# Two graph attention layers on 8 cores: P's low part turned by DMA, work of the heads on GpSimd, ScalarE and VectorE dealt out anew

## The chip, the cores and the metric

One Trainium2 chip; the program runs on all 8 cores, one batch element on each, with nothing sent between them. The metric is the device time in microseconds of the slowest core.

## The reference

For each batch element (2048 nodes, 256 channels, `adj` a 0/1 matrix shared by all):

```python
h1, h2, h3 = x @ W1, x @ W2, x @ W3
e = leaky_relu(h1 @ h2.T, 0.2); e = where(adj > 0, e, -1e12)
x1 = layernorm(x + relu(softmax(e) @ h3))
q = (x1 @ W).reshape(N, 4, 64)                      # 4 heads
e = leaky(e_src[i] + e_dst[j], 0.2), masked by adj  # q @ a[:64], q @ a[64:]
out = layernorm(x1 + elu(softmax(e) @ q))
```

## The kernel before, in words

**First layer ("dense")**, `build_dense`: 16 row tiles t of 128 nodes. `make_e` writes the logits of a tile in four banks of 512 columns (L353, three f16 products per bank and channel half, in place of one in f32). VectorE's `mask` (L676) adds the edge bias and takes the bank's maximum, writing f32 `probs`, which has two slots; `leaky` (L702, VectorE) and one `exponentials` over 2048 columns (L523, ScalarE) make P in f32. TensorE's `turn_p` turns P in f32 through PSUM (L388, 16 blocks of 128x128 per tile); `high_pT` (L531, ScalarE) rounds each turned bank to f16, and `low_pT` (L709, VectorE) makes the rest, PSUM less `pT_hi`. `make_pv` then has three products per block (L403 to L405). The program of a tile stands in one loop over t on each engine, written by hand: TensorE makes the logits of tile t+1 between turning and multiplying tile t. Beside this run the residual, layer norm and `make_q` of tile t-1 (L415, L425), `linked` (L511, ScalarE: edges of the turned adjacency as fp8), `make_bias` (L655, VectorE), every second tile `make_y` (L336), and from tile 10 on the first steps of the second layer (`near_step`, `near_cut`). SyncE loads adj and turned adj, 512 KB at a time, four a tile. `scale_w` (L773 to L783, VectorE) stands at the end of tile 0's part and waits for GpSimd's inverse norm (L288, then L291).

**Second layer ("heads")**, `build_heads`: 4 heads of 16 blocks j, numbered n = 16h + j. A "step" (L1166, ScalarE, relu with a huge scale over `s_all`, which shares its memory with `probs`) says where the logit is positive; a "cut" (two VectorE instructions on int32 words, L1267 and L1269) makes from it two fp8 masks of block n, in a ring of 20. TensorE sums the masks with `v`, the weighed values in a high and a low f16 part (L1085, 64 products a block); the eight tiles of half 0 of a head come first over all j, then those of half 1. `weigh` (L1298) makes `values` and `low_part` (L1304) the low part, both VectorE; `high_part` (L1196) is ScalarE's. When a half is summed, VectorE takes it (`scale_low`, `combine`, `invert`, `mix`), ScalarE makes the exponential (`grow`, L1202), and VectorE adds both parts of the elu to x (`add_grown` L1352, `add_positive` L1359). The last half is summed in groups of tiles, `GROUPS`, so that its layer norm and stores can follow group by group; `early_moments` (L1366) are the moments of the three older heads. GpSimd has the inverse deviations only (L1256).

Of the kernel before, what the change touches and what calls it, by code (L numbers as in the profile page):

```python
# [19 lines left out]
P = 128  # L20
# [21 lines left out]
PT_RING = 3  # L42
EDGE_BITS = 0x40404040
# [4 lines left out]
NEAR_STEPS = {10: (0, 1), 11: (2, 3), 12: (4, 5, 6), 13: (7, 8), 14: (9,), 15: (10, 11, 12), 16: (13, 14)}  # L48
NEAR_CUTS = {14: (0, 1), 15: (2, 3, 4, 5)}
# [7 lines left out]
def build_dense(nc, sems, st, s_first, edge_rows, xT, x, adj, adj_turned, w1T, w2T, W3, W, a):  # L57
# [16 lines left out]
    with ExitStack() as ctx:  # L74
# [16 lines left out]
        pT_lo = sb("pT_lo", [P, PT_RING, BANK], F16)  # L91
# [26 lines left out]
        y_lo = sb("y_lo", [P, 2, KC, YN], F16)  # L118

# [10 lines left out]
        pT_ps = ps("pT_ps", [P, 2, BANK])  # L130
        out_ps = ps("out_ps", [P, BANK])
# [7 lines left out]
        x_loaded = sem("x_loaded")  # L139
# [31 lines left out]
        pT_lo_full = sem("pT_lo_full")  # L171
# [42 lines left out]
        def sync_program(sp):  # L214
# [17 lines left out]
            def load_turned_edges(j, half):  # L232
                n = 2 * j + half
                if n > 1:
                    sp.wait_ge(linked_full, n - 1)
                sp.dma_start(adjT_in[:, half], adj_turned[j * P:(j + 1) * P, half * EDGE_HALF:(half + 1) * EDGE_HALF]
                             ).then_inc(adjT_loaded[half], 16)

            def spread_s(part):

                first, last = S_PARTS[part]
                into = st.s_near[:] if part == 0 else probs[:, (NT - 2) % 2, first * P:last * P]
                sp.wait_ge(s_part_full, part + 1)
                sp.dma_start(s_first[first:last, :], st.s_rows[0:last - first, :]).then_inc(s_part_stored, 16)
                sp.wait_ge(s_part_stored, 16 * (part + 1))
                if part == 1:
                    sp.wait_ge(pT_turned, NB * (NT - 1))
# [3 lines left out]
            for t in range(1, NT):  # L251
                for half in range(2):
                    load_edges(t, half)
                for half in range(2):
                    load_turned_edges(t - 1, half)
                if t == 1:
                    sp.dma_start(x_all[:], x.rearrange("(t p) c -> p t c", p=P)).then_inc(x_loaded, 16)
                if t == S_PART_AT[0] + 2:
                    spread_s(0)
            load_turned_edges(NT - 1, 0)  # L260
            spread_s(1)
            load_turned_edges(NT - 1, 1)
# [46 lines left out]
        def tensor_program(pe):  # L309
# [68 lines left out]
            def turn_p(t, c):  # L378
                n = NB * t + c
                if c == 0:  # L380
                    pe.wait_ge(probs_full, t + 1)
                if n == 0:
                    pe.wait_ge(ident_ready, 1)
                if n >= 2:
                    pe.wait_ge(pT_lo_full, n - 1)
# [1200 lines left out]
```

## Time and profile before

| | us |
|---|---|
| median of 3 runs (lowest, highest) | 416.32 (415.99, 416.69) |
| the profiled execution's own time | 417.22 |
| its span, slowest core | 415.4 |
| spans of all cores | 408.6 to 415.4 |
| granted TensorE clock, mean of a core | 0.989 to 0.996 |

| engine, slowest core | busy us | share |
|---|---|---|
| TensorE matmul | 390.7 | 94% |
| VectorE | 341.8 | 82% |
| ScalarE | 276.7 | 67% |
| GpSimd | 31.8 | 8% |

The span is that of the first to the last instruction of the core; the time of the execution is 1.8 us more. An engine's busy share is a mean over stages: up to 60 us the start, to 254 us the tiles of the first layer, to 265.7 us the passage, to 406.9 us the heads' sums, then the end.

### The profile page before, as it was taken

The numbers are of one execution on the slowest core, as the hardware profiler recorded it, in microseconds if no ns is written. First come the engines' busy times: TensorE is split into PE (matmuls) and PEld (weight loads), VectorE is DVE, ScalarE is ACT, GpSimd is POOL, SyncE is SP. The second block draws the span as 40 slices with busy tenths as digits, with TensorE's granted clock in tenths as the row PEclk, the third lists the DMA queues.
The fourth block names the chain that finished last, engine by engine and source line by source line (L and its number), as shares of the span: only waits on it lengthen the run. The fifth ranks groups of instructions, "written<-read, shape, count | busy, mean of one in ns | idle before, by whom it ended". The sixth has DMA issues, their size and how long they took to land.

```text
span 415.4 us, 14055 instructions; the slowest of 8 cores (408.6 to 415.4 us)
## 1 busy us (share of the span) xinstructions
PE 390.7 (94%) x6189; PEld 328.3 (79%) x6189; DVE 341.8 (82%) x835; ACT 276.7 (67%) x318; POOL 31.8 (8%) x49
## 2 busy tenths in 40 slices
PE   8899989999999999979999989899897999999991
PEld 8756667678667776756787679899897999999991
DVE  2499698778887887758888878999988999978985
ACT  2525454655465646547776668799999999999153
POOL 0300000100110011001001111000000000000021
PEclk9999999999999999999999999899999999999997
DMA  7779556345643563474536312302002000000024
GB/s 193 219 171 301 130 159 204 72 147 189 200 126 90 194 204 82 173 200 105 164 140 204 105 35 75 106 5 105 5 3 89 18 5 3 6 3 5 3 68 141
DMA packets 16968, 46.17 MB, mean 111 GB/s; under 512 B 1597, under 2 KB 6922, under 8 KB 16522
## 3 DMA queue, kind: packets, MB, share of 16 engines
q1 hardware_dynamic: 16906, 45.27, 36.4%
q8 instruction: 48, 0.79, 0.8%
q14 instruction: 14, 0.11, 0.1%
HBM read 43.12 MB, written 2.14 MB: 109 GB/s over the span
## 4 chain that ended last, share of the span: by engine, by line
PE 40%; ACT 28%; DVE 14%; issue 9%; DMA 6%; POOL 1%; SPq 1%; POOLq 0%; DVEq 0%; ACTq 0%
ACT masks L1166 23%; PE e_ps L353 14%; PE out_ps L403 6%; PE out_ps L405 5%; PE out_ps L404 5%; PE pT_ps L388 5%; DMA probs<-xT 3%; PE x_ps L425 2%; DMA s_near<-s_first 2%; PE y_ps L336 2%; DVE probs L676 1%; ACT v L1196 1%; DVE pT_lo L709 1%; ACT grown L1202 1%; DVE masks L1267 1%
## 5 line engine op out<-in xcount | busy, mean ns | idle before, releaser
L1085 PE MATMUL acc<-v,masks 128*128 128x65 f16 x4096 | 136.4, 194 | 4.8 <-DVE masks L1269 3.4
L1085 PEld LDWEIGHTS acc<-v,masks 128*128 128x128 fp8e4 x4096 | 135.4, 98 | 5.8 <-DVE masks L1269 4.1
L1166 ACT ACTIVATE masks<-probs,d_huge 128x2048 fp8e4<-128x2048 f32 (+1 forms) x64 | 108.5, 1773 | 0.0
L531 ACT ACTIVATE pT_hi<-pT_ps 128x512 f16<-128x512 f32 x64 | 38.2, 597 | 69.9 <-PE pT_ps L388 69.7
L403 PE MATMUL out_ps<-h_hi,pT_hi 128*128 128x257 f16 x256 | 70.6, 276 | 5.0 <-DVE pT_lo L709 5.0
L405 PE MATMUL out_ps<-h_hi,pT_lo 128*128 128x257 f16 x256 | 69.9, 273 | 0.0
L404 PE MATMUL out_ps<-h_lo,pT_hi 128*128 128x256 f16 x256 | 69.5, 271 | 0.0
L676 DVE CUSTOM_DVE_ANT_0 probs<-e_ps,edge_bias 128x512 f32<-128x512 f32 x64 | 43.6, 683 | 12.7 <-PE e_ps L353 12.7
L709 DVE TENSOR_TENSOR pT_lo<-pT_ps,pT_hi 128x512 f16<-128x512 f32 x64 | 43.8, 685 | 9.9 <-ACT pT_hi L531 9.9
L1267 DVE SCALAR_TENSOR_TENSOR masks<-masks,adjT 128x512 int32<-128x512 int32 (+1 forms) x80 | 46.2, 578 | 6.9 <-ACT masks L1166 6.9
L353 PE MATMUL e_ps<-xT_hi,y_hi 128*128 128x512 f16 x128 | 48.5, 379 | 0.8 <-DVE bankmax L676 0.8
L353 PE MATMUL e_ps<-xT_lo,y_hi 128*128 128x512 f16 x128 | 48.5, 379 | 0.0
L353 PE MATMUL e_ps<-xT_hi,y_lo 128*128 128x512 f16 x128 | 48.5, 379 | 0.0
L1269 DVE TENSOR_TENSOR masks<-masks,adjT 128x512 int32<-128x512 int32 (+1 forms) x80 | 46.3, 579 | 0.0
L702 DVE SCALAR_TENSOR_TENSOR probs<-probs 128x1024 f32<-128x1024 f32 x32 | 38.9, 1216 | 0.0
L388 PE MATMUL pT_ps<-ident,probs 128*128 128x128 f32 x256 | 38.4, 273 | 0.4 <-ACT probs L523 0.4
L388 PEld LDWEIGHTS pT_ps<-ident,probs 128*128 128x128 f32 x256 | 30.8, 141 | 7.2 <-ACT probs L523 1.2
L523 ACT ACTIVATE probs<-probs,shift 128x2048 f32<-128x2048 f32 x16 | 32.0, 2002 | 6.2 <-DVE probs L702 6.1
L403 PEld LDWEIGHTS out_ps<-h_hi,pT_hi 128*128 128x128 f16 x256 | 24.8, 97 | 11.7 <-DVE pT_lo L709 6.8
L511 ACT ACTIVATE adjT<-adjT_in 128x1024 fp8e4<-128x1024 int32 x32 | 33.5, 1046 | 0.0
L404 PEld LDWEIGHTS out_ps<-h_lo,pT_hi 128*128 128x128 f16 x256 | 25.3, 99 | 4.2
L405 PEld LDWEIGHTS out_ps<-h_hi,pT_lo 128*128 128x128 f16 x256 | 24.7, 97 | 3.6
(146 smaller groups left out, 499.3 us busy)
## 6 DMA issues: line engine op xcount, KB each, us to landing
adj_in<-adj SPq DMA_DIRECT2D x32, 512.0 KB, 7.9
adjT_in<-adj_turned SPq DMA_DIRECT2D x32, 512.0 KB, 6.0
probs<-s_rows SPq DMA_DIRECT2D x3, 1024.0 KB, 5.3
probs<-xT SPq DMA_DIRECT2D x4, 512.0 KB, 11.1
x_all<-x SPq DMA_DIRECT2D x1, 2048.0 KB, 21.1
out<-x_all SPq DMA_DIRECT2D x16, 128.0 KB, 1.9
q<-w SPq DMA_DIRECT2D x2, 256.0 KB, 8.6
s_near<-s_first SPq DMA_DIRECT2D x1, 512.0 KB, 7.2
```

Of the source, the lines that this page charges most:

```text
L353: ins = nc.tensor.matmul(e_ps[:, n % E_RING, :], y[:, slot, k, row:row + P], xt[:, bank, k, :], start=(i == 0), stop=(i == 3 * KC - 1))
L388: ins = nc.tensor.transpose(pT_ps[:, c % 2, m * P:(m + 1) * P], probs[:, t % 2, j * P:(j + 1) * P], ident[:])
L403: nc.tensor.matmul(out_ps[:, 0:C + 1], w_hi, h3_hi[:, j, :], start=(j == 0), stop=False)
L404: nc.tensor.matmul(out_ps[:, 0:C], w_hi, h3_lo[:, j, :], start=False, stop=False)
L405: ins = nc.tensor.matmul(out_ps[:, 0:C + 1], w_lo, h3_hi[:, j, :], start=False, stop=(j == NT - 1))
L676: nc.vector.tensor_tensor_reduce(out=probs[:, t % 2, cols], in0=e_ps[:, n % E_RING, :], in1=edge_bias[:, cols], scale=1.0, scalar=-3e38, o ...
L702: nc.vector.scalar_tensor_tensor(out=probs[:, t % 2, cols], in0=probs[:, t % 2, cols], scalar=ALPHA, in1=probs[:, t % 2, cols], op0=ALU.mu ...
L709: nc.vector.tensor_tensor(pT_lo[:, n % PT_RING, :], pT_ps[:, c % 2, :], pT_hi[:, n % PT_RING, :], ALU.subtract).then_inc(pT_lo_full, 1)
L1085: ins = nc.tensor.matmul(into, weights, v[:, h % 2, j, m, l], start=(first and unit == m == l == 0), stop=True, skip_group_check=True)
L1166: nc.scalar.activation(masks[:, slot(NT * h + j), 0, cols], s_row, ACT.Relu, bias=d_huge[:, h, j:j + 1], scale=HUGE, saturate=False).then_ ...
L1267: nc.vector.scalar_tensor_tensor(out=mask_words[:, slot(NT * h + j), 1, words], in0=at, scalar=EDGE_BITS, in1=edges, op0=ALU.bitwise_xor, ...
L1269: nc.vector.tensor_tensor(at, at, edges, ALU.bitwise_and).then_inc(full, 1)
```

## The change

First layer. `probs[:, 0]` holds P in f32 and `probs[:, 1]` its two f16 parts, so P has one slot where it had two. The leaky relu goes from VectorE to ScalarE (Prelu, two halves; the row maximum's too), the exponential is taken in two halves. VectorE splits P before it is turned (`split_high`, `split_low`). TensorE turns only the high part, in f16; the low part is turned by DMA, 128x1024 at a time, from SyncE's queue (`turn_low`). `make_pv` becomes `make_pv_high` for each bank and `make_pv_low` for each half row, at the end of a tile. SyncE's order is new; x is loaded in four quarters. `scale_w` moves within tile 0, and its two large instructions go to ScalarE.

```diff
-            for t in range(1, NT):
-                for half in range(2):
-                    load_edges(t, half)
-                for half in range(2):
-                    load_turned_edges(t - 1, half)
-                if t == 1:
-                    sp.dma_start(x_all[:], x.rearrange("(t p) c -> p t c", p=P)).then_inc(x_loaded, 16)
...
+            def turn_low(t, half):
+                n = 2 * t + half
+                sp.wait_ge(p_lo_full, n + 1)
+                if n >= LOW_RING:
+                    sp.wait_ge(pv_made, n - LOW_RING + 1)
+                sp.dma_start_transpose(pT_lo[:, n % LOW_RING], p_lo[:, half * N // 2:(half + 1) * N // 2]
+                                       ).then_inc(pT_lo_full[half], 16)
...
-                    ins = nc.tensor.transpose(pT_ps[:, c % 2, m * P:(m + 1) * P], probs[:, t % 2, j * P:(j + 1) * P], ident[:])
+                    ins = nc.tensor.transpose(pT16_ps[:, c % 2, m * P:(m + 1) * P], p_hi[:, j * P:(j + 1) * P], ident16[:])
...
+            def make_pv_low(t, half):
+                pe.wait_ge(pT_lo_full[half], 16 * (t + 1))
+                for m in range(NT // 2):
+                    j = half * NT // 2 + m
+                    ins = nc.tensor.matmul(out_ps[:, 0:C + 1], pT_lo[:, (2 * t + half) % LOW_RING, m, :], h3_hi[:, j, :],
+                                           start=False, stop=(j == NT - 1))
                 ins.then_inc(pv_made, 1)
...
+            def leaky(t, half):
+                cols = slice(half * N // 2, (half + 1) * N // 2)
+                act.wait_ge(masked_full, NB * t + (half + 1) * NB // 2)
+                nc.scalar.activation(p_f32[:, cols], p_f32[:, cols], ACT.Prelu, alpha=ALPHA).then_inc(leaky_full, 1)
...
-                if bank == 0 and t >= 2:
-                    dve.wait_ge(pT_turned, NB * (t - 1))
+                    if t > 0:
+                        dve.wait_ge(p_lo_full, 2 * t - 1 + bank // (NB // 2))
...
-                nc.vector.tensor_tensor(pT_lo[:, n % PT_RING, :], pT_ps[:, c % 2, :], pT_hi[:, n % PT_RING, :],
-                                        ALU.subtract).then_inc(pT_lo_full, 1)
+            def split_high(t, half):
+                cols = slice(half * N // 2, (half + 1) * N // 2)
+                dve.wait_ge(probs_full, 2 * t + half + 1)
+                if t > 0:
+                    dve.wait_ge(pT_turned, NB * (t - 1) + (half + 1) * NB // 2)
+                nc.vector.tensor_copy(p_hi[:, cols], p_f32[:, cols]).then_inc(p_hi_full, 1)
+
+            def split_low(t, half):
+                cols = slice(half * N // 2, (half + 1) * N // 2)
+                dve.wait_ge(p_hi_full, 2 * t + half + 1)
+                if t > 0:
+                    dve.wait_ge(pT_lo_full[half], 16 * t)
+                nc.vector.tensor_tensor(p_lo[:, cols], p_f32[:, cols], p_hi[:, cols], ALU.subtract).then_inc(p_lo_full, 1)
```

Heads. GpSimd makes `values` of blocks 3 to 15 of head 0 and of heads 1 to 3, their high part (a DMA of its own queue that casts) and low part, and both additions of the elu for the six halves before the last whole one. VectorE makes six of the 48 whole steps itself. The passage between the layers has another order; the first three blocks are summed with the high part first.

```diff
+        OWN_STEPS = (21, 26, 36, 43, 50, 56)
...
-        GROUPS = (slice(0, 2), slice(2, 4), slice(4, 6), slice(6, 7), slice(7, 8))
+        GROUPS = (slice(0, 3), slice(3, 6), slice(6, 8))
...
+            def high_part(h):
+                pool.wait_ge(weighed_full, len(FIRST) - 1 + h)
+                if h >= 2:
+                    pool.wait_ge(acc_made, 4 * (h - 1))
+                nc.gpsimd.dma_start(v[:, h % 2, 0], values[:]).then_inc(v_hi_landed, 16)
...
+            def add_elu(k):
...
+                nc.gpsimd.tensor_scalar(grown[:, own], grown[:, own], 1.0, None, ALU.min).then_inc(under_one, 1)
+                nc.gpsimd.tensor_scalar(mixed[:, own], mixed[:, own], 0.0, None, ALU.max).then_inc(positive_full, 1)
...
+            def own_step(n):
...
+                nc.vector.tensor_scalar(masks[:, slot(n), 0], s_all[:, h % 2], minus_d[:, h, j:j + 1], 2.0,
+                                        ALU.is_ge, ALU.mult, saturate=False).then_inc(own_step_full, 1)
...
-            early_moments(slice(0, NT))
+            early_moments(slice(0, HALF))
```

TensorE, one tile of the first layer, from the product of a turned bank on. Before (the three products alternate; L388 turns a bank in f32):

```order
L405 MATMUL out_ps<-h_hi,pT_lo 128x257
L403 MATMUL out_ps<-h_hi,pT_hi 128x257
L404 MATMUL out_ps<-h_lo,pT_hi 128x256
L405 MATMUL out_ps<-h_hi,pT_lo 128x257
L388 MATMUL pT_ps<-ident,probs 128x128 x4
```

Of the change:

```order
L439 MATMUL out_ps<-h_hi,pT_hi 128x257
L440 MATMUL out_ps<-h_lo,pT_hi 128x256
L447 MATMUL out_ps<-h_hi,pT_lo 128x257 x16
L392 MATMUL e_ps<-xT_hi,y_hi 128x512
L392 MATMUL e_ps<-xT_lo,y_hi 128x512
```

The sixteen products with the low part have gone behind all those with the high part, to the end of the tile; their number is the same, and so is that of the turned blocks.

SyncE's queue in the first tiles, where loads stood alone. Of the change (L226 adj, L244 turned adj, L252 the low part, L272 x):

```order
L226 DMA adj_in<-adj 128x1024 x2
L272 DMA x_all<-x 128x4x256
L226 DMA adj_in<-adj 128x1024 x2
L252 DMA_TRANSPOSE pT_lo<-probs 128x8x128 x2
L244 DMA adjT_in<-adj_turned 128x1024
L226 DMA adj_in<-adj 128x1024 x2
L252 DMA_TRANSPOSE pT_lo<-probs 128x8x128
L244 DMA adjT_in<-adj_turned 128x1024
L252 DMA_TRANSPOSE pT_lo<-probs 128x8x128
```

Each half of P's low part stands behind loads of the same tile; x stands as a quarter, where it was one load of 2048 KB.

GpSimd, from the last sum of q on. Before:

```order
L302 TENSOR_TENSOR q_sum<-q_sum,q 128x260
L1256 TENSOR_TENSOR hrstd<-hvareps,minus_half 128x8
```

Of the change, to the second elu sum:

```order
L341 TENSOR_TENSOR q_sum<-q_sum,q 128x260
L1347 TENSOR_TENSOR values<-q,factor 128x780
L1347 TENSOR_TENSOR values<-q,factor 128x910
L1347 TENSOR_TENSOR values<-q,factor 128x2080
L1355 DMA v<-values 128x2080
L1359 TENSOR_TENSOR v<-values,v 128x2080
L1347 TENSOR_TENSOR values<-q,factor 128x2080
L1367 TENSOR_SCALAR grown<-grown 128x512
L1368 TENSOR_SCALAR mixed<-mixed 128x512
L1370 TENSOR_TENSOR x_all<-grown,x_all 128x8x64
L1374 TENSOR_TENSOR x_all<-mixed,x_all 128x8x64
```

Where GpSimd had nothing in the heads, 35 instructions stand now, in this order and pattern.

## Rows read from the trace of the kernel before

**Rows 1.** The page's busy line, slowest core.
```profile
PE 390.7 (94%) x6189; PEld 328.3 (79%) x6189; DVE 341.8 (82%) x835; ACT 276.7 (67%) x318; POOL 31.8 (8%) x49
```
**Rows 2.** Spans of two cores.
```profile
core 2: 415.4 us, clock 0.989
...
core 7: 408.6 us, clock 0.996
```
**Rows 3.** Busy time of PE, PEld, DVE, ACT, POOL; clock; DMA share, GB/s.
```profile
90.00:120.00 30.00, 30.00 (x216) 21.83 (x215) 23.76 (x59) 16.03 (x27) 3.30 (x5) 1.00 0.48 142
```
**Rows 4.** Chain of waits, first layer: start, us, what.
```profile
104.28 2.59 PE e_ps L353 x12
...
117.47 2.59 PE e_ps L353 x12
...
131.98 2.59 PE e_ps L353 x12
```
**Rows 5.** Timeline of weight loads, core 2: start, us, what.
```profile
111.39 0.47 PEld L388 LDWEIGHTS pT_ps<-ident,probs 128*128 128x128 f32 x4
...
254.04 3.33 PEld L313 LDWEIGHTS pT_ps<-ident 128*128 128x128 bf16 x58
```
**Rows 6.** Page, costliest groups: busy us, mean ns, idle before.
```profile
L709 DVE TENSOR_TENSOR pT_lo<-pT_ps,pT_hi 128x512 f16<-128x512 f32 x64 | 43.8, 685 | 9.9 <-ACT pT_hi L531 9.9
...
L702 DVE SCALAR_TENSOR_TENSOR probs<-probs 128x1024 f32<-128x1024 f32 x32 | 38.9, 1216 | 0.0
```
**Rows 7.** Page, DMA issues: count, KB each, us to landing.
```profile
adj_in<-adj SPq DMA_DIRECT2D x32, 512.0 KB, 7.9
```
**Rows 8.** Inverse norm and the next VectorE work, timeline, core 2.
```profile
48.29 0.59 POOL L291 TENSOR_TENSOR scale<-square_sum,minus_half 128x1 f32<-128x1 f32 x1 [14.05 <-issue]
...
50.85 0.16 DVE L716 RECIPROCAL rden<-out_ps 128x1 f32<-128x1 f32 x1
```
**Rows 9.** The same two, core 7.
```profile
41.55 0.59 POOL L291 TENSOR_TENSOR scale<-square_sum,minus_half 128x1 f32<-128x1 f32 x1 [13.99 <-issue]
...
46.48 0.16 DVE L716 RECIPROCAL rden<-out_ps 128x1 f32<-128x1 f32 x1
```
**Rows 10.** TensorE's waits, whole span: total, times, longest.
```profile
PE out_ps L403 <- DVE pT_lo L709: 5.0, 5, 2.4
PE acc L1085 <- DVE masks L1269: 3.4, 6, 0.7
```
**Rows 11.** GpSimd beside VectorE near 19 us: timeline, then line L655.
```profile
18.86 2.13 POOL L284 TENSOR_TENSOR xT_lo<-probs,xT_hi 128x1024 f16<-128x1024 f32 x1
...
L655 DVE TENSOR_SCALAR edge_bias<-adj_in x32: 680/685/1896, 19.6 to 229.6; 128x1024 bf16<-128x1024 int32 x32
```
**Rows 12.** GpSimd's sum of q, alone and beside a cut, timeline.
```profile
118.44 0.73 POOL L302 TENSOR_TENSOR q_sum<-q_sum,q 128x260 f32<-128x260 f32 x1 [9.48 <-ACT q L552]
...
253.54 1.01 POOL L302 TENSOR_TENSOR q_sum<-q_sum,q 128x260 f32<-128x260 f32 x1 [4.26 <-ACT q L552]
253.54 0.42 DVE L1269 TENSOR_TENSOR masks<-masks,adjT 128x256 int32<-128x256 int32 x1
```
**Rows 13.** The heads' weight loads: first, an unbroken run, and the last.
```profile
265.71 15.85 PEld L1085 LDWEIGHTS acc<-v,masks 128*128 128x128 fp8e4 x484
...
301.27 12.30 PEld L1085 LDWEIGHTS acc<-v,masks 128*128 128x128 fp8e4 x384
...
406.82 0.13 PEld L1089 LDWEIGHTS acc<-mean_v,edgeless_row 128*128 128x128 fp8e4 x2
```
**Rows 14.** ScalarE's whole steps and VectorE's end, timeline.
```profile
291.25 17.13 ACT L1166 ACTIVATE masks<-probs,d_huge 128x2048 fp8e4<-128x2048 f32 x9
...
386.72 4.25 DVE L1366 BATCH_NORM_STATS2 hstats<-x_all 128x6 f32<-128x192 f32 x16
```
**Rows 15.** VectorE, one cut of 2048 columns, timeline.
```profile
295.51 0.69 DVE L1267 SCALAR_TENSOR_TENSOR masks<-masks,adjT 128x512 int32<-128x512 int32 x1
296.11 0.69 DVE L1269 TENSOR_TENSOR masks<-masks,adjT 128x512 int32<-128x512 int32 x1
```

More of the change, by code:

```diff
@@ L170, in build_dense @@
         pT_hi_full = sem("pT_hi_full")
-        pT_lo_full = sem("pT_lo_full")
+        p_hi_full = sem("p_hi_full")
+        p_lo_full = sem("p_lo_full")
+        pT_lo_full = [sem(f"pT_lo_full{half}") for half in range(2)]
+        pv_high_made = sem("pv_high_made")
         pv_made = sem("pv_made")
@@ L260, in sync_program, with load_x @@
-            load_turned_edges(NT - 1, 0)
+            def load_x(quarter):
+                tiles = slice(quarter * NT // 4, (quarter + 1) * NT // 4)
+                sp.dma_start(x_all[:, tiles], x[tiles.start * P:tiles.stop * P].rearrange("(t p) c -> p t c", p=P)
+                             ).then_inc(x_loaded[quarter], 16)
+            load_turned_edges(0)
+            load_turned_edges(1)
+            for half in range(2):
+                load_edges(1, half)
+            load_x(0)
+            for half in range(2):
+                load_edges(2, half)
@@ new lines, in sync_program @@
+            for half in range(2):
+                turn_low(0, half)
+            for t in range(NT - 1):
+                if t == S_PART_AT[0]:
+                    store_s(0)
+                load_turned_edges(2 * t + 2)
+                if t == S_PART_AT[0]:
+                    spread_s(0)
+                if t + 3 < NT:
+                    for half in range(2):
+                        load_edges(t + 3, half)
+                turn_low(t + 1, 0)
+                if t < NT - 2:
+                    load_turned_edges(2 * t + 3)
+                turn_low(t + 1, 1)
+                if t < 3:
+                    load_x(t + 1)
@@ L576, in scalar_program @@
                 high_h3(unit)
+            leaky(0, 0)
+            leaky(0, 1)
+            leaky_maximum(0)
             high_h3(6)
-            exponentials(0)
+            exponentials(0, 0)
+            exponentials(0, 1)
             high_h3(7)
-            for t in range(NT):
-                more = t + 1 < NT
-                if more:
-                    if t > 0:
-                        relu(t - 1)
-                    high_pT(t, 0)
-                else:
-                    high_pT(t, 0)
+            for t in range(NT - 1):
+                if t > 0:
@@ L819, in vector_program @@
             low_h3(6)
+            for half in range(2):
+                split_high(0, half)
+                split_low(0, half)
             for t in range(NT - 1):
@@ L1017, in build_heads, with owned @@
         TAKEN_AT = (13, 22, 31, 41, 48, 56)
-        WEIGHED_AT, HIGH_AT, LOW_AT = (31, 39), (33, 42), (34, 44)
+        def owned(n):
+            return sum(own < n for own in OWN_STEPS)
         def of_piece(k):
@@ L1083, in sum_tile @@
                     weights = masks[:, slot(n), m, t * P:(t + 1) * P]
-                    for l in range(2):
-                        ins = nc.tensor.matmul(into, weights, v[:, h % 2, j, m, l], start=(first and unit == m == l == 0),
+                    for l in parts:
+                        ins = nc.tensor.matmul(into, weights, v[:, h % 2, l, j, m], start=(first and unit == m == l == 0),
                                                stop=True, skip_group_check=True)
@@ L1478, in vector_program @@
                 mix(k)
-                make_offset(g, before)
+                if g > 0:
+                    make_offset(g, before)
                 add_grown(k)
```

448 lines of the change are left out of this document (256 added, 192 removed).

## The prediction

> **What bounds the kernel now.** I read the busy line first: TensorE is busy 94% of the span, VectorE 82%, ScalarE 67%, GpSimd 8% [rows 1]. Then the windows: between 90 and 120 us TensorE is busy for 30.00 of 30 us at clock 1.00, VectorE for 23.76, ScalarE for 16.03, the DMA engines for 0.48 [rows 3]. The chain of waits says the same: a tile takes 13.19 us, or 14.51 with the y block (104.28 to 117.47 to 131.98), all of it TensorE's [rows 4]. So in the first layer only fewer or shorter TensorE instructions shorten a tile, as long as the others keep up in 12 to 13 us. In the heads the sums run from 265.71 to 406.95, 141.2 us [rows 13]. An unbroken run starts 384 products in 12.30 us, 0.032 each [rows 13]; 4096 of them and 128 for rows without edges would take 135.3, so TensorE idles 5.9 us there, 3.4 of it waiting for masks [rows 10]. ScalarE, which makes a step in 17.13 / 9 = 1.90 us [rows 14], against 64 products = 2.05, is what keeps masks late. The end, from 406.95 to 415.4, is VectorE's, which comes late because all sixteen early moments, 4.25 us, stand ahead of it at 386.72 [rows 14].
>
> **First layer, TensorE.** Four f32 blocks are turned in 0.47 us [rows 5], the end of the last one in it, so 0.110 to 0.117 each, and I take the lower; the 58 products of 128 columns in 16-bit that keep the engine warm take 3.33, 0.057 each [rows 5]. Turning in f16 is nearest to the latter: 16 tiles x 16 blocks x (0.110 - 0.057) = 13.6 us off TensorE. The ends of this term are 0 (a turned 16-bit block costs what an f32 one costs) and 13.6. The products with P are as many as before. A tile should take 12.3 or 13.7 us.
>
> **First layer, the others.** A tile is 13.85 us on average, so ScalarE works 16.03 / 30 x 13.85 = 7.4 us in it and VectorE 11.0 [rows 3]. ScalarE gets two Prelu of 1024 columns, near 1.0 each by half of a step's 1.90 [rows 14], and a third small one, near 0.2: 9.6, and some 12 in the tiles with two near steps. VectorE loses two leaky of 1.22 and four low parts of 0.685, 5.2 in all [rows 6], and gets two casts near 0.69 (L655's median for 1024 columns [rows 11]) and two differences near 1.22: 3.8. It has 9.6. Both fit in 13. But P has one slot now: mask, Prelu, maximum, shift, exponential and split follow each other between VectorE and ScalarE, and in the near tiles this round of some 12 us has no slack to TensorE's 12.3. I allow 2 us of new stalls in all (0 to 6). Before, TensorE waited five times for the low part from VectorE, 5.0 us, 2.4 at once [rows 10]; those waits go with their cause, save 1.1 that belongs to the start: -3.9. Net -1.9.
>
> **The low part by DMA.** No row shows a turning DMA. Its data are due late: the halves are ready some 7 and 8 us after the last logits of their tile and are used 17 and 18 us after them, so 10 us hide each. SyncE's queue puts each behind two 512 KB loads, which land in 7.9 us [rows 7], and that is hidden too. What must hold is throughput: loads take 0.48 of the engines [rows 3], 6.2 us of a tile, which leaves 6.7 us for two halves, 3.4 each. By bytes half of a 512 KB load is 4.0 at most, since that figure has the queue ahead of it in it; lower ends of 1 us a half cost nothing. I cost it at nothing; the other end is a rival.
> The Trainium skill (DMA: Bandwidth & Descriptors, "Latency and other measured facts") gives DMA_TRANSPOSE 261 GB/s. By that a half of 256 KB would be an estimated 1.0 us, and the term zero; no run here shows it yet.
>
> **The start.** On core 2 the inverse norm comes at 48.29 us and VectorE's next tile begins at 50.85; on core 7 it comes at 41.55, before VectorE asks for it, and the tile begins at 46.48 [rows 8, 9]. That 4.4 us is most of what sets core 2 off from core 7, 415.4 against 408.6 [rows 2]. GpSimd's 14 us before it are issue time under a full DMA queue with 2048 KB of x in it. The change cuts those to 512 KB and gives turned adj a place where the queue was empty; it also asks for the norm earlier, at some 40 us. I take -4.4 (the norm in time on all cores); the other end is +3, if it still comes at 48. Core 7 gains nothing here: it is the check below.
>
> **The passage** loses a cast and brings the factors ahead of the late s: -1.0 (0 to -2).
>
> **The heads.** ScalarE loses six steps of 1.90 and three high parts near 1.9, 17 us [rows 14]: it no longer sets the pace. VectorE loses values, low parts and elu sums, some 22 us, and gets six steps near 1.3. If nothing else happens, the 5.9 us of idle TensorE go. But GpSimd's work is at VectorE's cost. A two-input GpSimd instruction of 1024 elements takes 2.13 us and one of 260 takes 0.73 [rows 11, 12]: 1.83 ns an element, so 2080 take 4.06, 512 take 1.19. While one ran to 20.99, VectorE's edge bias, begun at 19.6, took 1.896 in place of 0.685: it waited for GpSimd's end [rows 11]. And q's sum took 1.01 in place of 0.73 where it began together with half of a cut, 0.42, which lost nothing [rows 12]. So VectorE's cuts hold GpSimd off, and GpSimd holds off VectorE's fast one-input instructions, such as the own steps; whether a cut that comes second waits too, no row shows.
> Up to the values of the last head GpSimd needs 1.7 + 1.9 + 6 x 4.06 + 4 x 3.9 (elu) = 43.6 us; VectorE's instructions of the contending kinds, 20 half cuts near 0.65, 45 whole ones of 1.20, from start to start [rows 15], 4 for head 0's values, 5 own steps of 1.3, take 78. Together 121.6; TensorE reaches the last head after 3 x 33.8 = 101.4 us. If every microsecond excluded the other, the values would come 20 us late; if none did, never. The two rows show waiting one way each and part of an instruction without access, so I take 8 us of TensorE waiting for values or masks: heads +2.1 against before (from -5.9 to +14).
> The Trainium skill (GPSIMD Engine Reference, "Key points") says that GpSimd shares its SBUF interfaces with VectorE, with contention from instructions "in a 2-port perf mode or with two SBUF inputs". Both rows agree with it for the cases they show; taken to the full it is the second rival.
>
> **The end.** Half of the early moments, 2.1 us, move off the way, and three groups have fewer small instructions than five: from the last product on, chain and store make 6.5 in place of 8.45: -2.0.
>
> **Sum** for the profiled execution: -13.6 - 1.9 - 4.4 - 1.0 + 2.1 - 2.0 = -20.8, so 417.2 - 20.8 = 396.4; the median of the runs is 0.9 below the profiled one: **395.5**. Core 7 by the same terms without the start and with 1 us less of old waits comes to 408.6 - 15.4 = 393.2 span, 395.0 time: the cores draw level.
>
> **Rivals.**
> 1. No contention that matters: GpSimd's work falls in the gaps, heads -5.9: 387.5. For it: values have a whole head of time. Against it: both collisions in rows 11 and 12. 0.17.
> 2. Full exclusion: heads +14: 407.5. For it: edge bias waited to the end of GpSimd's instruction. In the trace TensorE would wait before heads 1 to 3 for `v`. 0.22.
> 3. The turning DMA doesn't keep pace, and the whole first layer runs at its rate: place, TensorE before the low products of every tile. Each us beyond 3.4 a half costs 30 us over 15 tiles; slower than before from 4.1 us a half on; at 5 it is 395.5 + 48 = 443. For it: no row shows the operation, and it moves 2-byte elements. Against it: 10 us of cover and half the DMA time free. 0.13.
> 4. The f16 turning is no shorter than the f32 one, so the change does not do what it is meant to do on TensorE: 409. Against it: 0.057 a block of the warm-up row. 0.05.
> My forecast has 0.43, with a range of its own from 391 to 401.
>
> **Numbers.** Forecast and rivals 1, 2 and 4 lie between 386 and 411 and hold 0.87, less some for mishaps of two at once; the third is left out. What a measurement of this kernel can tell from no change is about 0.2%, 0.8 us. Faster by more: 0.43 + 0.17 + 0.22 + 0.05, less 0.02 = 0.85; within: 0.02; slower: 0.13.
>
> **What would show it.** Right: L425's blocks start 0.057 apart and tiles 12.3 and 13.7; no wait of L447 for the DMA; the inverse norm before 40 us; cores within 3 us of each other; waits of L1085-like sums for values made by GpSimd, near 8 us; GpSimd's 2080 elements well over 4.06. Wrong: TensorE waiting in every tile, on the DMA or on P's halves, or waits in the heads beyond 15 us or under 2.

## The result and the profile after

| | before | changed |
|---|---|---|
| median, us | 416.15 | 421.84 |
| lowest | 415.98 | 420.31 |
| ratio, 95% interval | | 1.0122 (1.0088 to 1.0156) |
| profiled execution, span | 415.4 | 418.5 |

A median has in it the executions that fell in a slower state of the chip, of the changed kernel one of four, at 442.44 us, and a ratio leaves them out.

The change makes the kernel 1.2% slower. I had forecast 395.5 us, 5% faster. Four stages, read for core 2 from the first logits to the last instruction, say where it went:

| us, core 2 | before | changed | difference | forecast |
|---|---|---|---|---|
| first logits to last product with P | 233.7 | 219.6 | -14.1 | -19.9 |
| passage to the heads' first sum | 11.5 | 10.8 | -0.7 | -1.0 |
| the heads' sums | 141.2 | 159.3 | +18.1 | +2.1 |
| last product to the end | 8.4 | 7.0 | -1.4 | -2.0 |

The first logits come 0.7 us earlier on this core, so its span grows by 1.2. Core 7 wins 8.7 us in the first layer and loses 16.2 in the heads (141.8 to 158.0); the heads of the other six cores go the same way. Three cores of the changed kernel, span and mean clock, against [rows 2]:

```profile
core 0: 418.5 us, clock 0.966
...
core 2: 416.6 us, clock 0.974
...
core 7: 416.3 us, clock 0.972
```

All cores now lie between 415.2 and 418.5, where they lay between 408.6 and 415.4.

**First layer.** The chain of waits of the changed kernel on core 0 (start, us, what), against [rows 4]:

```profile
88.45 2.59 PE e_ps L392 x12
...
102.12 2.59 PE e_ps L392 x12
...
114.66 2.59 PE e_ps L392 x12
```

A tile takes 13.67 us with the y block and 12.54 without, where it took 14.51 and 13.19. Counted from start to start, four f16 blocks are turned in 0.23 us, and four f32 ones took 0.43 to 0.44. TensorE's timeline before, core 2:

```profile
111.50 0.60 PE L388 MATMUL pT_ps<-ident,probs 128*128 128x128 f32 x4
111.93 0.27 PE L415 MATMUL x_ps<-ident,x_all 128*128 128x128 f32 x1
```

And changed, core 0:

```profile
104.54 0.39 PE L425 MATMUL pT_ps<-ident,probs 128*128 128x128 f16 x4
104.77 0.38 PE L392 MATMUL e_ps<-xT_hi,y_hi 128*128 128x512 f16 x1
```

The windows of core 2 in the first layer and in the worst of the heads (columns as in rows 3):

```profile
90.00:120.00 30.00, 30.00 (x238) 21.78 (x237) 24.19 (x60) 21.90 (x37) 3.51 (x5) 1.00 0.94 228
...
300.00:322.00 22.00, 12.09 (x256) 11.53 (x253) 19.26 (x15) 16.16 (x9) 14.82 (x6) 0.69 0.14 49
```

In the first row TensorE is still busy without a gap; the DMA engines have gone from 0.48 [rows 3] to 0.94. In the second, TensorE works for 12.09 us of 22, at a mean granted clock of 0.69, while VectorE is busy for 19.26 with 15 instructions. Fifteen in 19 us is the thing to stop at: an instruction takes 1.28 us on average there. TensorE's waits in the first layer and in the heads, core 2 (total, times, longest):

```profile
PE x_ps L458 <- DVE x_all L814: 2.2, 4, 1.3
PE e_ps L392 <- DVE bankmax L751: 1.8, 1, 1.8
...
PE acc L1166 <- DVE masks L1406: 18.0, 12, 4.5
```

The 18.0 us stand against 3.4 before [rows 10]. What VectorE did meanwhile, in its timeline:

```profile
301.24 0.69 DVE L1404 SCALAR_TENSOR_TENSOR masks<-masks,adjT 128x512 int32<-128x512 int32 x1
301.85 1.09 DVE L1406 TENSOR_TENSOR masks<-masks,adjT 128x512 int32<-128x512 int32 x1
302.87 0.68 DVE L1404 SCALAR_TENSOR_TENSOR masks<-masks,adjT 128x512 int32<-128x512 int32 x1
303.47 1.76 DVE L1406 TENSOR_TENSOR masks<-masks,adjT 128x512 int32<-128x512 int32 x1
305.15 1.75 DVE L1404 SCALAR_TENSOR_TENSOR masks<-masks,adjT 128x512 int32<-128x512 int32 x1
306.83 4.61 DVE L1406 TENSOR_TENSOR masks<-masks,adjT 128x512 int32<-128x512 int32 x1
311.37 4.22 DVE L1404 SCALAR_TENSOR_TENSOR masks<-masks,adjT 128x512 int32<-128x512 int32 x1
315.51 0.68 DVE L1406 TENSOR_TENSOR masks<-masks,adjT 128x512 int32<-128x512 int32 x1
```

And GpSimd in the same stretch:

```profile
301.65 1.64 POOL L1368 TENSOR_SCALAR mixed<-mixed 128x512 f32<-128x512 f32 x1
303.26 1.43 POOL L1370 TENSOR_TENSOR x_all<-grown,x_all 128x512 f32<-128x512 f32 x1
304.83 1.53 POOL L1374 TENSOR_TENSOR x_all<-mixed,x_all 128x512 f32<-128x512 f32 x1
306.32 4.57 POOL L1359 TENSOR_TENSOR v<-values,v 128x2080 f16<-128x2080 f32 x1
310.98 4.07 POOL L1347 TENSOR_TENSOR values<-q,factor 128x2080 f32<-128x2080 f32 x1
```

Read the two side by side. The sum L1370 runs to 304.69; the half cut that began at 303.47 ends at 305.23, 0.54 us later. L1359 runs to 310.89 and the half cut begun beside it ends at 311.44, 0.55 later; L1347 to 315.05 and its cut to 315.59. So in each case a half cut that met a GpSimd instruction with two inputs did its work only when that one had ended. Between 303.5 and 315.6 VectorE finished four halves that take 0.6 us each. L1374, which ends at 306.36, gives a fourth case (the cut ends at 306.90).
The Trainium skill (SBUF — State Buffer, "SBUF: two separate sides") calls the pair of ports that the two engines share an exclusive lock: of an instruction of VectorE with two SBUF inputs and one of GpSimd that reads SBUF, the first to start has it for its whole length. The trace agrees here, with 0.54 or 0.55 us from GpSimd's end to the cut's end four times in a row; run 5 has cases that differ from it.

The price over all heads is in the grouped lines, core 2 (busy us, mean ns):

```profile
L1404 DVE SCALAR_TENSOR_TENSOR masks<-masks,adjT 128x512 int32<-128x512 int32 x48 | 47.0, 979 | 2.8 <-ACT masks L1260 2.5
L1406 DVE TENSOR_TENSOR masks<-masks,adjT 128x512 int32<-128x512 int32 x48 | 43.9, 915 | 0.0
```

96 halves of 0.685 would be 65.8 us; they took 90.9. With the half-size cuts (22.4 us for 20 pairs, 16.8 in the experiment where GpSimd is idle) and one `mean_v` instruction of 3.85 in place of 0.43, VectorE lost some 34 us to GpSimd in the heads. The work it was rid of had taken it 24: 14 us for six instructions of 2.32 (values and low part), 2.1 for values of the first head, 8.2 for twelve elu sums of 0.69. And it got six own steps, 8.3 us.

### The profile page after: what moved, and what is told of

Its sections match the earlier page's. It is cut to its first block, busy times and chain, and to the rows that moved or that the text cites. A ratio compares the mean times of both kernels' runs of the same rounds, so it can differ in the third digit from the quotient of the medians.

```text
span 418.5 us, 14255 instructions; the slowest of 8 cores (415.2 to 418.5 us)
## 1 busy us (share of the span) xinstructions
PE 378.9 (91%) x6189; PEld 314.1 (75%) x6189; DVE 350.8 (84%) x757; ACT 290.9 (70%) x372; POOL 111.7 (27%) x82
## 4 chain that ended last, share of the span: by engine, by line
PE 44%; DVE 32%; issue 11%; ACT 8%; DMA 3%; POOL 1%; SPq 1%; POOLq 0%; DVEq 0%; ACTq 0%
PE e_ps L392 15%; DVE masks L1406 10%; DVE masks L1404 9%; PE out_ps L447 5%; PE out_ps L439 5%; ACT masks L1260 5%; PE out_ps L440 5%; PE acc L1166 4%; DMA probs<-xT 3%; PE pT_ps L425 3%; PE x_ps L468 3%; DVE masks L1435 2%; PE y_ps L375 2%; DVE sums L1484 1%; DVE sums L1476 1%
## 5 line engine op out<-in xcount | busy, mean ns | idle before, releaser
L1260 ACT ACTIVATE masks<-probs,d_huge 128x2048 fp8e4<-128x2048 f32 (+1 forms) x58 | 97.0, 1752 | 0.4 <-PE acc L1166 0.4
L1404 DVE SCALAR_TENSOR_TENSOR masks<-masks,adjT 128x512 int32<-128x512 int32 (+1 forms) x80 | 62.6, 782 | 2.8 <-ACT masks L1260 2.5
L1406 DVE TENSOR_TENSOR masks<-masks,adjT 128x512 int32<-128x512 int32 (+1 forms) x80 | 60.7, 759 | 0.0
L593 ACT ACTIVATE pT_hi<-pT_ps 128x512 f16<-128x512 f16 x64 | 37.9, 592 | 8.8 <-PE pT_ps L425 8.7
L780 DVE TENSOR_TENSOR probs<-probs 128x1024 f16<-128x1024 f32 x32 | 39.2, 1225 | 1.1
L585 ACT ACTIVATE probs<-probs,shift 128x1024 f32<-128x1024 f32 x32 | 35.0, 1151 | 2.1 <-DVE shift L765 2.1
L341 POOL TENSOR_TENSOR q_sum<-q_sum,q 128x260 f32<-128x260 f32 x14 | 13.6, 968 | 80.9 <-ACT q L614 80.9
L573 ACT ACTIVATE probs<-probs 128x1024 f32<-128x1024 f32 x32 | 33.6, 1054 | 1.3 <-DVE bankmax L751 1.3
L773 DVE CAST probs<-probs 128x1024 f16<-128x1024 f32 x32 | 28.0, 874 | 4.5 <-ACT probs L585 4.4
L447 PE MATMUL out_ps<-h_hi,pT_lo 128*128 128x257 f16 x256 | 31.6, 274 | 0.0
```

The lines of the kernel that those rows point to most:

```text
L447: ins = nc.tensor.matmul(out_ps[:, 0:C + 1], pT_lo[:, (2 * t + half) % LOW_RING, m, :], h3_hi[:, j, :], start=False, stop=(j == NT - 1))
L585: nc.scalar.activation(p_f32[:, cols], p_f32[:, cols], ACT.Exp, bias=shift[:, t % 2:t % 2 + 1]).then_inc(probs_full, 1)
L593: nc.scalar.activation(pT_hi[:, n % PT_RING, :], pT16_ps[:, c % 2, 0:BANK], ACT.Copy).then_inc(pT_hi_full, 1)
L780: nc.vector.tensor_tensor(p_lo[:, cols], p_f32[:, cols], p_hi[:, cols], ALU.subtract).then_inc(p_lo_full, 1)
L1260: nc.scalar.activation(masks[:, slot(NT * h + j), 0, cols], s_row, ACT.Relu, bias=d_huge[:, h, j:j + 1], scale=HUGE, saturate=False).then_ ...
L1404: nc.vector.scalar_tensor_tensor(out=mask_words[:, slot(NT * h + j), 1, words], in0=at, scalar=EDGE_BITS, in1=edges, op0=ALU.bitwise_xor, ...
```

## The experiments

**Theory A**: a GpSimd instruction with two SBUF inputs takes its whole time from VectorE's cuts, so the heads' loss is GpSimd's. **Theory B**: the loss is that of the six own steps and their order. **Theory C**: the values reach TensorE late over GpSimd's queue and its DMA. All kernels are the changed one with the edit named, and "kernel 4" is that of run 4; ratios are to the kernel before on the same chip, with 95% intervals.

**1. Values back.** `weigh` and `low_part` of heads 1 to 3 and of the first head's two large groups go to VectorE, `high_part` to ScalarE, at their old places.

```diff
-            weigh(1, slice(0, NT))
-            high_part(1)
-            low_part(1)
...
+                if n in (NT, 33, 42):
+                    high_part({NT: 1, 33: 2, 42: 3}[n])
...
+                if n in (7, 31, 39):
...
+                    weigh(v_of, slice(0, NT), values[:], weighed_full)
```

> Values and their low part go back to VectorE, the high part to ScalarE; the elu sums stay on GpSimd. Theory A (a GpSimd instruction with two SBUF inputs takes its whole time from VectorE's cuts): 6 x 4.07 + 3.6 us of such instructions go, VectorE gets 18 us of its own; the stretch with low part and values between 306 and 316 us loses its long cuts (4.61 and 4.22 us), no cut longer than about 1.8 us is left. Heads near 150 us in place of 159, time near 411. Theory B (the loss is that of VectorE's own steps and of their order, GpSimd does no harm): heads stay at 157 to 161, time 418 to 423. Theory C (the values come late to TensorE over GpSimd's queue and its DMA): heads near 142, time 403.

Measured 414.74 us, ratio 0.993 (0.9907 to 0.9954); heads 151.1 to 151.5 us on all cores. No cut is over 1.77 us. Core 2, the same group as above:

```profile
L1399 DVE SCALAR_TENSOR_TENSOR masks<-masks,adjT 128x512 int32<-128x512 int32 x48 | 40.1, 836 | 3.5 <-ACT masks L1260 3.3
```

The heads are as A has them to 1.5 us (near 150 expected), the time is 3.7 us over what I gave (on this chip the kernel before takes 417.72). B expected no gain and C all of it; neither is the sole cause.

**2. Elu back.** The GpSimd part of the sums goes, VectorE has its two fused instructions at n = first + 6 and first + 7 again.

```diff
-            add_elu(0)
...
+                    if n == first + 6:
+                        add_grown(k)
+                    if n == first + 7:
+                        add_positive(k)
```

> Both elu additions go back to VectorE at the places that they had before the change; GpSimd keeps values, low part and the casting DMA. Theory A: 12 GpSimd instructions of 1.45 us with two inputs and 12 of one input go, VectorE gets 12 x 0.69 = 8.3 us back; it wins some 12 us; the cuts of 1.1 and 1.76 us vanish, the two of over 4 us stay beside low part and values. Heads near 148, time near 410. Theory B: heads 157 to 161, time 418 to 423. Theory C: the same as B, or worse.

Measured 411.59 us, 0.9859 (0.9832 to 0.9886); heads 147.3 to 149.8. The two cuts of over 4 us are still there (longest 4.64), those of 1.76 are gone.

**3. Both back, own steps kept.** The two edits together.

> Values and elu both back on VectorE and ScalarE, GpSimd idle in the heads; VectorE's six own steps stay. Theory A: every whole cut takes 1.20 us again, heads 139 to 143 us, time 401 to 404. Theory B: VectorE has 22 us more to do and keeps its own steps, so heads 160 or more, time 420 or more. Theory C: heads near 142 as well; it is E1 that tells A from C.

Measured 403.87 us, 0.9679 (0.9648 to 0.971); heads 141.3 to 142.5. The cuts on core 2:

```profile
L1395 DVE TENSOR_TENSOR masks<-masks,adjT 128x512 int32<-128x512 int32 x48 | 32.9, 685 | 0.0
L1393 DVE SCALAR_TENSOR_TENSOR masks<-masks,adjT 128x512 int32<-128x512 int32 x48 | 32.8, 684 | 4.2 <-ACT masks L1260 4.0
```

All 96 halves take 0.685 again, though VectorE has more of its own to do than in the changed kernel. On core 2 the values' return shortens the heads by 7.8 us (159.3 to 151.5), that of the elu by 12.0 (to 147.3), both by 16.9 (to 142.4), which is 2.9 less than the sum. The slowdown is GpSimd's; B is refuted, since its own steps are still in.

**4. No own steps either.**

```diff
-        OWN_STEPS = (21, 26, 36, 43, 50, 56)
+        OWN_STEPS = ()
```

> As the run before, and all 48 whole steps on ScalarE again: the heads nearly as before the change, under the new first layer. Both theories: heads 141 to 143 as before the change, time 402 to 404. It prices the own steps: against the run before, A says that they are worth 0 to -3 us where GpSimd is idle, B that they cost 10 or more.

Measured 403.55 us, 0.9663 (0.9627 to 0.9699); heads 140.2 to 141.1. The interval overlaps that of run 3: with GpSimd quiet, the own steps are worth nothing that the times can tell, and the heads are 1.1 to 1.4 us shorter without them. They took 11 us off ScalarE and put 7.6 on VectorE, which was as full: from 262 to 380 us of core 2 it is busy for 107.0 us without them, ScalarE for 109.3.

**5. Which GpSimd instructions hold VectorE.** In kernel 4, seven GpSimd instructions in the last head, on memory no longer used; the output is not touched by them.

```diff
+            forms = (
+                (45, lambda: nc.gpsimd.tensor_tensor(flat[:, 0:1040], flat[:, 0:1040], flat[:, 1040:2080], ALU.add)),
+                (48, lambda: nc.gpsimd.tensor_scalar(flat[:, 1040:2080], flat[:, 1040:2080], 1.0, None, ALU.max)),
...
+            for i, (n, form) in enumerate(forms):
+                pool.wait_ge(mask_full, n - NT + 1)
```

> The kernel of the run before (GpSimd idle in the heads, no own steps), and in the last head seven GpSimd instructions of one kind each on 1040 elements (one on 512 or so of 2 bytes), on memory that is no longer used, each started at a given cut. Theory A: those with two SBUF inputs (f32 add, f16 subtract, f32 product) hold VectorE's cuts for their whole time, about 2.0 us each: a cut half of 2.0 to 2.7 us in place of 0.685. Those with one input or none (max with a constant, cast, memset) hold it for at most 0.4 us in all. Rival A2 (any GpSimd instruction holds VectorE while it runs): all seven lengthen a cut by their own time.

GpSimd's timeline on core 2:

```profile
339.59 2.71 POOL L1388 TENSOR_TENSOR values<-values 128x1040 f32<-128x1040 f32 x1 [91.00 <-DVE masks L1412]
345.94 3.23 POOL L1389 TENSOR_SCALAR values<-values 128x1040 f32<-128x1040 f32 x1 [3.65 <-DVE masks L1412]
351.09 3.91 POOL L1390 CAST values<-values 128x1040 f16<-128x1040 f32 x1 [1.93 <-DVE masks L1412]
355.13 0.97 POOL L1391 MEMSET values<- 128x1040 f32 x1
357.55 3.21 POOL L1392 TENSOR_SCALAR values<-values 128x1040 f16<-128x1040 f16 x1 [1.46 <-DVE masks L1412]
362.02 1.92 POOL L1393 TENSOR_TENSOR values<-values 128x1040 f16<-128x1040 f16 x1 [1.25 <-DVE masks L1412]
367.58 4.77 POOL L1394 TENSOR_TENSOR values<-values 128x1040 f32<-128x1040 f32 x1 [3.65 <-DVE masks L1412]
```

And VectorE's, where a row is longer than its kind and where it isn't:

```profile
339.96 2.88 DVE L1412 TENSOR_TENSOR masks<-masks,adjT 128x512 int32<-128x512 int32 x1
...
348.46 0.68 DVE L1410 SCALAR_TENSOR_TENSOR masks<-masks,adjT 128x512 int32<-128x512 int32 x1
...
354.28 1.27 DVE L1410 SCALAR_TENSOR_TENSOR masks<-masks,adjT 128x512 int32<-128x512 int32 x1 [0.18 <-ACT masks L1260]
...
358.06 1.46 DVE L1410 SCALAR_TENSOR_TENSOR masks<-masks,adjT 128x512 int32<-128x512 int32 x1
...
363.34 0.56 DVE L1482 TENSOR_TENSOR sums<-acc,s_more 128x390 f32<-128x390 f32 x1 [1.41 <-PE acc L1170]
...
369.89 0.69 DVE L1412 TENSOR_TENSOR masks<-masks,adjT 128x512 int32<-128x512 int32 x1
370.76 2.15 DVE L1410 SCALAR_TENSOR_TENSOR masks<-masks,adjT 128x512 int32<-128x512 int32 x1 [0.18 <-ACT masks L1260]
```

The f32 sum holds a half cut to its end (342.30, the cut ends at 342.84). The maximum with a constant in f32 runs 3.23 us, and the half cut that begins in it, at 348.46, takes 0.68. The cast and the f16 maximum each lengthen one half cut, by 0.6 and 0.8 us, more than the 0.4 I had given; the memset none beyond that. The one beside the cast ends at 355.55, again 0.55 us after the cast's end, so the cast did hold it, and spared only the four halves that ran on before that one without a pause. So A2 is refuted by the f32 maximum, A holds for two inputs in f32, and for one input it was too mild, with one case of each kind. The f16 subtraction met a VectorE sum whose first input is in PSUM, which took its usual 0.56. The last row shows the other side: VectorE had a run of two-input instructions under way when the f32 product was issued at 367.58; the four half cuts up to 369.89 were not held, GpSimd's instruction became 4.77 us long, and only the half cut after VectorE's next pause, 0.18 us, waited for its end at 372.35. In the changed kernel the sum at 303.26 got in between two halves without any pause. So either engine can be the one that waits; what decides it is left open. The f32 maximum reads SBUF and started first, and the f32 product started ahead of the cuts that kept it out: by the rule of the Trainium skill (SBUF — State Buffer, "SBUF: two separate sides") both should have held VectorE, and here the measurement decides.

**6. The high part by DMA, nothing else of GpSimd.** Kernel 4, with `high_part` as the changed kernel has it and the low part two blocks later.

```diff
-                if n in (NT, 33, 42):
-                    high_part({NT: 1, 33: 2, 42: 3}[n])
+            for h in range(1, H):
+                high_part(h)
```

> As the kernel with all heads' work on VectorE and ScalarE and no own steps, but the high part of heads 1 to 3 is again cast by the DMA of GpSimd's queue, which has no arithmetic. If the DMA itself does VectorE no harm (theory A), ScalarE is rid of 3 x 1.96 us and the heads take 0 to 3 us less than 140 to 141, time 400 to 403.5; no cut is longer than 0.8 us. If the DMA or its issue blocks VectorE (theory C's remainder), cuts beside it are longer by the 0.6 us of its issue or more, and the time is 403 to 406.

Measured 399.49 us, 0.961 (0.9548 to 0.9673), the lowest time of all; heads 138.0 us on four cores (136.3 to 139.5). The cuts are at 0.685. C's remainder is refuted.

**7. Turned twice.** Kernel 4, with two turnings for each half.

```diff
+                sp.dma_start_transpose(pT_lo[:, n % LOW_RING], p_lo[:, half * N // 2:(half + 1) * N // 2]
+                                       ).then_inc(turned_once, 16)
+                sp.wait_ge(turned_once, 16 * (n + 1))
```

> Each half of P's low part is turned twice, one after the other into the same place, so its path takes about twice as long (median 4.4 us from issue to landing, so some 3 us more, and SyncE's queue stands still for it twice a tile). Between the low part's making and its first product lie 8.1 to 12.1 us, 5.3 in the last tile. If the cover is what I took it for, the time stays within 3 us of the kernel without it, 402 to 407, with a wait in the last tile. If the turning DMA was near its limit (my rival), every tile waits, 3 us or more each, 440 or more.

Measured 485.87 us, 1.1659 (1.1624 to 1.1695), 80 us over what my own reading gave; what I had named as the sign of the rival, 440 or more with waits in the tiles, is what came. TensorE's waits between 60 and 250 us, core 2:

```profile
PE out_ps L451 <- DMA pT_lo<-probs: 49.9, 14, 7.3
```

I had added 3 us to one path. But each turning takes 4.1 us from issue to landing (median of 64), and with only one outstanding, four of them are 16.4 us of SyncE's queue in a tile of 13.1, and the loads stand behind them. The run says that the queue has no room for a second serial round. It does not say how near the engines are to their limit, for which the share of 0.94 asked; run 12 does.

**8. Five groups at the end.** Kernel 4 with the groups of before and one tile normalised by VectorE.

```diff
-        GROUPS = (slice(0, 3), slice(3, 6), slice(6, 8))
+        GROUPS = (slice(0, 2), slice(2, 4), slice(4, 6), slice(6, 7), slice(7, 8))
```

> As the kernel with all heads' work on VectorE and ScalarE and no own steps, but the last half is summed in the five groups of before and only the last tile is normalised by VectorE. From the last product to the end 7.1 to 7.9 us become 8.0 to 8.5 if the groups are the gain of the end, and stay if it is the early moments alone; the sums' own length changes by under 1 us.

Measured 406.0 us, 0.9741 (0.9708 to 0.9774). From the last product to the end 11.0 to 11.7 us, 4 us more, where I had given 1. Each group is a chain over VectorE, ScalarE and GpSimd of some 3 us (its first instructions start at 386.49, 389.44, 392.76, 395.24 on core 2), and five of them no longer fit beside the sums once half of the moments stand there too. That prices five groups with split moments, and not five groups alone: the kernel before had five groups too, with all moments ahead of them, and its end was 8.4 us.

**9 to 11. On one chip.** Run 9 is kernel 6 with `OWN_STEPS = (26, 43, 56)`; run 10 is kernel 4 once more; run 11 is kernel 6 with all sixteen early moments ahead of the last whole half.

```diff
-            early_moments(slice(0, HALF))
+            early_moments(slice(0, NT))
...
-            early_moments(slice(HALF, NT))
```

> As the kernel with all heads' work on VectorE and ScalarE and the high part by DMA, and three of the six own steps (blocks 26, 43, 56) on VectorE again. If VectorE is what sets the masks' pace once GpSimd is quiet (it is busy without a gap), three more instructions of 1.27 us cost 0 to +4 us; if ScalarE still does, they give 0 to -3 us.

> The kernel with all heads' work on VectorE and ScalarE and no own steps once more, now on the same chip as the one with the high part by DMA, to price that DMA: theory A says 2 to 4 us slower than the kernels of this call with it, heads 140 to 141 against 138; if the difference seen so far is one of chips, they are within 1 us.

> As the kernel with the high part by DMA, but all sixteen early moments stand ahead of the last whole half, as before the change, with the three groups kept. From the last product to the end 7.1 us: if the split of the moments is what shortened the end, it grows by 1 to 2.1 us; if the groups alone did, it stays within 0.5 us.

Run 9: 400.93 us, 0.9647 (0.9617 to 0.9677), heads 137.8 to 140.6. Run 10: 402.06, 0.967 (0.9649 to 0.969), heads 140.2 to 140.9 but for one core. Run 11: 401.45, 0.9662 (0.9635 to 0.9689), heads mostly 138, the end 8.2 to 8.9 us in place of 7.1. So three own steps are again worth nothing that can be told. The casting DMA takes 2 us off the heads in the traces, as expected. The times don't settle it: run 10 is 0.6 and 1.1 us slower than the two kernels with that DMA, each of which differs by one more edit, where I had given 2 to 4, and the intervals overlap. With three groups, the split of the moments gives 1.1 to 1.8 us at the end, within what was expected.

**12. A burden on the DMA engines.** Kernel 6, and behind each turned half a copy of 512 KB that nobody waits for.

```diff
+                sp.dma_start(st.burden[n * P:(n + 1) * P], adj[t * P:(t + 1) * P, half * EDGE_HALF:(half + 1) * EDGE_HALF]
+                             ).then_inc(burdened, 16)
```

> As the kernel with the high part by DMA, and behind each turned half SyncE's queue copies 512 KB of adj to a place in memory that nobody reads; nothing waits for it. The DMA engines are busy for 0.88 of the stretch from 60 to 210 us, where they were for 0.51 before the change. If that share is real occupation, two more copies a tile, 1.7 us each by the loads, don't fit: 11.1 + 3.3 = 14.4 us against a tile of 13.1, so TensorE waits for P's low part, and the time is 15 to 60 us longer. If the turning holds the engines without needing them, the time stays within 3 us.

Measured 443.14 us, 1.0561 (1.0534 to 1.0587), by the ratios some 40 us over kernel 6. Core 2, window of 60 to 210 us, then TensorE's first wait of the whole span:

```profile
60.00:210.00 150.00, 125.69 (x925) 86.87 (x925) 98.30 (x222) 86.75 (x142) 13.59 (x18) 0.96 1.05 234
```

```profile
PE out_ps L450 <- DMA pT_lo<-probs: 22.2, 14, 4.1
```

The profile counts the engines as full (1.05), and TensorE waits for the low part in nearly every tile, so the turning leaves no room for two more copies. The copies cost more than I gave: a tile takes 16.8 us here, 17.6 us of engines by the share, which leaves an estimated 3 us for each copy, not 1.7. They stand in SyncE's queue as the turnings do, and the run does not tell a full queue from full engines by itself; it is the share of 1.05 that speaks for the engines.

## Why the prediction was wrong

**The step that failed is the heads' contention, +8 us where it was +24.** I had both collisions in [rows 11, 12] and had worked out that full exclusion asks for 121.6 us where TensorE needs 101.4. Then I took 8 us and not 20, because "The two rows show waiting one way each". The timeline and run 5 show a half cut that comes second waiting to the end, the case that no row of before had. From the -5.9 us of a perfect ring the heads went to +18.1, past my end of +14. Runs 1 to 3 give it back, 16.9 us of it. Rival 2, which had 0.22, had the mechanism, and its price was still low: VectorE lost some 34 us, not the 20 by which I had the values late. My price was that of late values; what came late was the masks, 18.0 us of TensorE's waits, and they have no whole head of time to spare as the values have. **In this case GpSimd's work was not merely no help, it cost VectorE more than doing it itself**: 2080 elements take GpSimd 4.07 us, all of it VectorE's when they meet, and VectorE 2.32 by itself.

**The turning** was right in mechanism and size: 0.0575 us a block against 0.1095, so 13.3 us where I had 13.6; the y tile shortened by 0.84, 16 times the difference. Rival 4 is out.

**New stalls and old waits were mis-sized.** The first layer gave 5.8 us less than its terms on core 2 and on core 7 alike (8.7 where 14.5 was due there). For the old waits on the low part I had 3.9 us, and 2.9 on core 7; TensorE's waits on core 7, before:

```profile
PE out_ps L403 <- DVE pT_lo L709: 1.2, 2, 1.0
```

So by the sum the new stalls there are 5.8 us (-8.7 = -13.3 - 1.2 + 5.8), where I had allowed 2 with an end of 6. The first three tiles lost some 3 us of it, in them the one wait for the mask of tile 1 (1.5 us, 1.8 on core 2), which stands until P's one slot is split. The tiles without the y block shortened by 0.65 in place of 0.84, since the weight load of x1's turning waits some 0.15 us for VectorE in most of them. The waits' rows of core 2 name 4.9 us (x1's turning 2.2, mostly in tile 1 and in the last ones, the mask 1.8, `gat` 0.9). VectorE's casts took 0.87 us where I had 0.69; what that did to the stalls is not shown.

**The start** came out by luck. Core 2 won 5.4 us more than core 7 in the first layer, as the terms had it (19.9 against 14.5), but not where I had put it. I had read the 4.4 us between the two cores as the wait for the inverse norm. VectorE's timeline on core 2 before has that wait in the brackets:

```profile
48.91 0.15 DVE L773 TENSOR_SCALAR scale<-scale 128x1 f32<-128x1 f32 x1 [0.74 <-POOL scale L291]
```

And changed:

```profile
41.28 0.15 DVE L843 TENSOR_SCALAR scale<-scale 128x1 f32<-128x1 f32 x1 [1.85 <-POOL scale L330]
```

It was 0.7 us and is 1.9 now. The norm does come earlier, at 40.66 us on core 2 (34.8 to 43.0 on all cores; my mark was 40), but it is asked for earlier too, and on core 0, 43.03, VectorE waits 3.2 us for it. Before the change VectorE also waited 2.0 us for adj on core 2. Read tile by tile, core 2 was 3.7 us behind core 7 after its first three tiles before the change, and 0.9 after it: the start gave 2.8 us where I had 4.4. The other 2.6 us are one tile at 172.8 us, with the wait of 2.4 for the low part [rows 10]; I had 1.0 for that.

**The low part by DMA** cost nothing, as taken: TensorE waits 0.2 us for it on core 7, where a half took up to 9.3 us to land. The DMA issues of core 2 (count, median us to landing):

```profile
pT_lo<-probs SPq DMA_TRANSPOSE x32, 4.4
```

A half lands 4.4 us after its issue, 7.4 at most on this core, and is due 8.1 to 12.1 us after it is made, 5.3 in the last tile. My limit of throughput was nearer than I said. From 60 to 210 us the share on core 2 went from 0.51 to 0.88; with 10.8 and 11.5 tiles in that stretch that is 7.1 and 11.5 us of all engines a tile, so an estimated 2.2 us a half against the 3.4 that it may take. I cited the Trainium skill (DMA: Bandwidth & Descriptors, "Latency and other measured facts") for 1.0 us; this trace has it at 2.2, with the loads beside it, and here the measurement decides. Rival 3 did not come; the 9.3 us on core 7 and run 12 show that it stood close.

**The passage** gave 0.7 of 1.0 on core 2 and 0.1 on core 7. **The end** gave 1.4 of 2.0 on core 2 (0.7 on core 7). Its two causes don't add up as I had them: five groups with all moments early end in 8.2 to 8.4 us (before), three groups with all early in 8.2 to 8.9 (run 11), five with the moments split in 11.0 to 11.7 (run 8), three with them split in 7.0 to 7.8 (runs 4 and 6). Either alone gives nothing or costs; only both together gain. The kernel before has some other order there besides.

**The six own steps**, which I had as ScalarE's relief, were worth nothing even without GpSimd (runs 3 and 4, 9 and 6), where VectorE is as full as ScalarE.

## What to carry to other kernels

Before work goes from a busy VectorE to an idle GpSimd, ask whether both sides' instructions read two operands from SBUF. Where they do, price the move at GpSimd's full time on VectorE, not at nothing and not at half, and compare that with what VectorE needs itself. With one operand here an instruction of 3.2 to 3.9 us cost a cut 0 to 0.8 us (run 5), so it is cheaper, but not free. A free lane in the busy line is no free lane if it shares a door with the full one; what was handed to a DMA (the high part) lengthened no cut (run 6). The wait of a serial DMA is priced by the queue, not by one path.

## What the runs showed of the hardware

Here TensorE's waiting cost twice: after the waits on masks in head 1 the granted clock was lower, and the products were slower. TensorE's timeline of the changed kernel, core 2:

```profile
299.72 1.14 PE L1166 MATMUL acc<-v,masks 128*128 128x65 f16 x32 [0.72 <-DVE masks L1406]
...
311.50 1.94 PE L1166 MATMUL acc<-v,masks 128*128 128x65 f16 x32 [4.51 <-DVE masks L1406]
```

The windows around the two rows (columns as in rows 3):

```profile
286.00:300.00 14.00, 10.41 (x322) 9.81 (x319) 13.30 (x22) 10.27 (x7) 4.59 (x5) 1.00 0.22 42
...
310.00:316.00 6.00, 1.94 (x32) 1.78 (x32) 6.00 (x3) 6.00 (x4) 4.96 (x2) 0.50 0.37 153
```

The same 32 products take 1.14 us at a granted clock of 1.00, and 1.94 at 0.50, the lower of its two levels, after a wait of 4.5 us. Most of it lay in time that TensorE would have waited anyway, but the clock was still at 0.50 when the masks had caught up, from 316.25 to 320 us. The 68 products that start there within 3.74 us would need 2.2 at the 0.032 of an unbroken run [rows 13], so this cost an estimated 1.6 us.

A turning DMA holds its queue's engine for long: 1.23 us is the median length of its issue on SyncE, and a half of 256 KB takes the DMA engines an estimated 2.2 us, more than the estimated 1.8 us of a 512 KB load of adj by the share before (7.1 us a tile for four, with what else is loaded).
